# A fused attention and expert kernel: the fourth transpose of gathered rows issued ahead of loads and stores on SyncE

**Profile.** How to read it: one execution, slowest core, us unless ns; L and a number is a source line. 1 busy time by engine, 2 the same in 40 slices (tenths; PEclk the granted TensorE clock), 3 DMA queues, 4 the chain that set the end, 5 groups by cost and what they waited for, 6 DMA issues and landing times. The chain is left out here.

```text
span 9052.5 us, 209386 instructions
## 1 busy us (share of the span) xinstructions
PE 8235.6 (91%) x71268; PEld 4787.8 (53%) x71268; DVE 5760.9 (64%) x11525; ACT 4574.9 (51%) x7066; POOL 3756.1 (41%) x4974
## 2 busy tenths in 40 slices
PE   4465669999999999999999999999999999899999
PEld 3333335555555555555555555555555555467777
DVE  7889986677666666677667666766666665111111
ACT  3466765555555555555555555555555554111111
POOL 0056654444444444444444444444444444111111
PEclk8667669999999999999999999999999999999999
DMA  9952136656666665666666665566666656588886
GB/s 363 340 204 107 61 110 163 162 161 162 165 171 171 166 171 161 163 161 164 164 171 171 169 167 155 158 162 167 172 170 165 169 157 168 137 278 277 275 272 215
DMA packets 1038926, 1644.54 MB, mean 182 GB/s; under 512 B 656456, under 2 KB 676936, under 8 KB 1037904
## 3 DMA queue, kind: packets, MB, share of 16 engines
q1 hardware_dynamic: 944880, 1345.04, 49.4%
q0 software_dynamic: 93152, 287.65, 13.1%
HBM read 1103.63 MB, written 407.16 MB: 167 GB/s over the span
## 5 line engine op out<-in xcount | busy, mean ns | idle before, releaser
L876 PE MATMUL e_y<-e_xt,e_w 128*128 128x512 f16 x14520 | 3525.1, 380 | 113.0 <-DMA e_xt<-e_xg 95.0
L1198 POOL TENSOR_TENSOR a_pl<-a_p,a_ph 128x512 f16<-128x512 f32 x1024 | 1284.5, 1255 | 2622.4 <-ACT a_ph L967 2621.7
L966 ACT ACTIVATE a_p<-a_sc,a_escale 128x512 f32<-128x512 f32 x1882 | 1296.7, 689 | 2111.2 <-PE a_sc L733 2057.1
L1363 DVE TENSOR_REDUCE a_nmax<-a_mx 128x2 f32<-128x512 f32 x2048 | 1402.9, 687 | 1329.6 <-PE a_mx L750 1318.3
L876 PEld LDWEIGHTS e_y<-e_xt,e_w 128*128 128x128 f16 x14520 | 1372.3, 98 | 1500.8 <-issue 134.9
L902 PE MATMUL e_y<-e_w,e_yt 128*128 128x512 f16 x7480 | 1818.7, 379 | 29.2 <-DVE e_yt L1521 17.3
L967 ACT ACTIVATE a_ph<-a_sc,a_escale 128x512 f16<-128x512 f32 x1882 | 1285.3, 683 | 1.9 <-issue 1.8
L902 PEld LDWEIGHTS e_y<-e_w,e_yt 128*128 128x128 f16 x7480 | 705.9, 97 | 788.7 <-DVE e_yt L1521 42.3
L750 PE MATMUL a_mx<-a_ks,a_qs 96*128 96x256 f16 x4096 | 844.6, 290 | 176.2 <-DVE a_nmax L1363 175.0
L1879 PE MATMUL h_y<-h_xt,h_w 128*128 128x256 f16 x6600 | 736.0, 274 | 79.2 <-DMA h_xt<-h_xg 41.8
L733 PE MATMUL a_sc<-a_qs,a_ks 128*128 128x512 f16 x1882 | 740.2, 393 | 66.4 <-ACT a_ph L967 49.6
(11 more groups left out here) (207 smaller groups left out, 10187.5 us busy)
## 6 DMA issues: line engine op xcount, KB each, us to landing
e_w<-w_parts SPq DMA_DIRECT2D x935, 512.0 KB, 3.5
h_w<-w_parts SPq DMA_DIRECT2D x425, 512.0 KB, 6.5
w_parts<-w_parts SPq DMA_DIRECT2D x136, 512.0 KB, 4.5
a_x<-in_x SPq DMA_DIRECT2D x64, 1024.0 KB, 6.3
a_xres<-in_x SPq DMA_DIRECT2D x64, 1024.0 KB, 6.2
out<-a_xres SPq DMA_DIRECT2D x64, 1024.0 KB, 8.2
xn_parts<-a_xhl SPq DMA_DIRECT2D x64, 1024.0 KB, 8.3
xn_parts<-e_xg SPq DMA_DIRECT2D x56, 1024.0 KB, 13.0
```

The source lines that it names most:

```text
L876: last = pe.matmul(Y[:, bank, :], w1r[:, t % RING, h, pw, :], xT[:, px, h, :], start=r == 0, stop=r == 3 * HT - 1)
L966: act.activation(PF[:, q, :], src, ACT.Exp, scale=escale[:, sp_:sp_ + 1])
L1198: pool.tensor_tensor(PL[:, kv % 2, q // 2, q % 2, :], PF[:, q, :], PH[:, kv % 2, q // 2, q % 2, :], ALU.subtract).then_inc(n["p_low"], 1)
L1363: dve.reduce_max(nmax[:, half, kv * G + 2 * gp:kv * G + 2 * gp + 2], MX[:, q % 2, :, :], AX.X, negate=True).then_inc(n["maxed"], 1)
```

**Timings so far.**

| | before |
|---|---|
| time, median of 3 runs (lowest to highest) | 9044.13 us (9042.27 to 9057.07) |
| time of the profiled execution | 9054.23 us |
| span of the profiled execution | 9052.5 us |
| TensorE busy | 8235.6 us (91%) |
| VectorE busy | 5760.9 us (64%) |
| ScalarE busy | 4574.9 us (51%) |
| GpSimd busy | 3756.1 us (41%) |
| mean granted TensorE clock | 0.949 of full speed |

**Computes.**

```python
# x (64, 256, 1024), ctx_512 (64, 256, 256), router_w (8, 1024), w1 (8, 1408, 1024), w2 (8, 1024, 704)
q = layernorm(x)                           # 32 query heads, 8 key and value heads of 32 columns, k = v = ctx_512
x = x + softmax(q @ k.T / sqrt(32)) @ v
xf = layernorm(x).reshape(-1, 1024)        # 16384 tokens
topk_vals, topk_idx = top_k(xf @ router_w.T, 2)
topk_w = softmax(topk_vals)
for each (token, expert) pair:             # 32768 pairs, sorted by expert
    gate, up = split(xf[token] @ w1[expert].T, 2)
    y = (silu(gate) * up) @ w2[expert].T
    x[token] += topk_w * y
```

**Change tried.** In position 7 of a step, `turn_rows(m1, 3)` stood last: behind the load of the next x, the store of x1 and the transfers of the row maxima. It now stands first in that position, ahead of the three. GpSimd's order, all waits and all transfers stay as they are.

```diff
                     if soon and k == 6:
                         turn_rows(m1, 2)
+                    if soon and k == 7:
+                        turn_rows(m1, 3)
                     if k == 7 and on(i + 1):
                         load_x(i + 1)
                     if k == 7 and on(i - 2):
...
                     b, p = mtu(i, k - 1)
                     if k % 2 == 1 and on(b):
                         max_rows(b, p)
-                    if soon and k == 7:
-                        turn_rows(m1, 3)
```

**After the run.**

| | before | after |
|---|---|---|
| time, median (lowest to highest) | 9043.2 us (9038.24 to 9057.07) | 8931.86 us (8930.6 to 8938.39) |
| span of the profiled execution | 9052.5 us | 8930.5 us |
| TensorE busy | 8235.6 us | 8222.2 us |
| idle ahead of the experts' first products | 113.0 us | 0.0 us |

The account below looks back on a forecast made before the run. The prediction took TensorE to bound the kernel where the change acts, waiting 95.0 us for transposed rows: 9044 - 95 + 8 = 8957 us, range 8935 to 9010, with chances 0.88 faster, 0.08 same, 0.04 slower.

Parts of the forecast that it names:

- TensorE bounds the fused part and regularly stands for the transposed rows: Fused part, 55 expert blocks: TensorE's first product stands 95.0 us in all on transposed rows, about 1.7 us a block.
- The rows are late because of SyncE's order, not because of the gather: Block shown: gathered rows there by 4079.6 at the latest; fourth transpose issued at 4087.33, behind load, store and max rows.
- Issued some 7.7 us earlier, four times the mean wait, the transpose is in time: Fourth transpose on SyncE: waiting only for the gather, issued at about 4079.6, so nearly all 95.0 us should go.
- The size: 95 us gone, 8 us given back, 87 us in all: Whole kernel: 9044 us less 95 us of waits for transposed rows, plus 8 us kept back, gives 8957 us.
- The 8 us kept back for waits on VectorE and for busier transfer queues: Allowance of 8 us against the gain, for waits on VectorE at the block's start and busier transfer queues.
- Load of x and store of x1, moved back, cost nothing: SyncE: both move from 4077.11 and 4078.29 to about 4083; used only in the next step, many us later.
- The strongest way to slower, SyncE standing on the gather while the maxima go late: Gather lands 8 us later, max rows 5 us late, scores wait in half the blocks: about 9090 us; slower 0.04.

**Why the prediction was right in direction and short in size.**

The main cause of the 111.3 us: TensorE had stood 113.0 us in all ahead of the first product of the 55 blocks, for the fourth transpose of gathered rows, and stands 0.0 us there after the change. With the change made for odd blocks alone, 65 us went, where those blocks had held 66.7 us of waits. Both the place behind the row maxima and the place behind the two large transfers made the wait: with the transpose moved ahead of the load of x and the store of x1, but left behind the maxima, 68.3 us of it stayed.

- *TensorE bounds the fused part and regularly stands for the transposed rows:* right.
- *The rows are late because of SyncE's order, not because of the gather:* right. Before, the transpose was issued 9.2 us (median) behind its gather's landing, afterwards 0.08 us. The Trainium skill ("Perfetto Trace Analysis", DMA Instruction — HWDGE (DVE, Sync)) says that a transfer's slice starts only once its semaphores are satisfied; the trace agrees, since the hold shows in no row of the transpose itself, whose issue begins at 4087.33 us, but only in the distance to the landing of its gather at 4078.1 us.
- *Issued some 7.7 us earlier, four times the mean wait, the transpose is in time:* right here (the landing of a gather counts from the start of its issue, so in the block that was read it could go 9.2 us earlier), but the step counted the issue alone and not the landing. Issued as early, but behind the load of x and the store of x1, the transpose took 18.1 us to land in place of 4.7, TensorE stood 304.5 us, and the kernel took 9342 us. With the same order and the scatter of the second piece left out it landed after 10.4 us and the kernel took 8945.7 us. So it matters that the change put the transpose ahead of at least one of the two large transfers as well: behind one alone the kernel took 8934.93 or 8936.32 us. The Trainium skill ("DMA: Bandwidth & Descriptors", Issuing engines are not separate DMA queues) says that transfers begun by different engines run on the same 16 DMA engines and interleave; the trace agrees, with 1998 packets of SyncE's queue and 149 of GpSimd's within the 12 us in which the transpose crept.
- *The size: 95 us gone, 8 us given back, 87 us in all:* this is the step that failed, in two of its terms. The idle time of the first products was 113.0 us; 95.0 of it was ended by a named transfer, and the forecast took that part for the whole. The other 18.0 us were seven waits marked "issue", one a block like the 48 named ones, and they went too. And a change in the length of the products themselves was put at nothing, but they took 3506.3 us in place of 3525.1, 18.8 us less; the section on the hardware shows why.
- *The 8 us kept back for waits on VectorE and for busier transfer queues:* right in kind, but about twice as much came back. Between 1450 and 7400 us the waits of TensorE in the kernel after hold two lines on VectorE and one without a named releaser that the kernel before has not in this stretch:

```profile
PE a_mx L750 <- DVE a_nmax L1363: 8.1, 28, 0.5
PE a_sc L733 <- issue: 2.8, 8, 0.7
PE a_mi L823 <- DVE a_cpow L1446: 2.7, 12, 0.3
```

  The spans of the two traced executions are 122.0 us apart: 113.0 us of waits, 18.8 us of shorter products and 7.0 us ahead of the first block, less 16.8 us that came back. The 7.0 us are of that one execution of the kernel before: in all six experiments, the slow one too, TensorE was ready for the first block 4.0 to 6.8 us sooner than in it. So it is in part luck that 9044.1 - 113.0 gives 8931.1 us where 8931.86 was measured: the other terms nearly cancel, and the traced execution of the kernel before, with 9054.23 us, lay 11 us above the median.
- *Load of x and store of x1, moved back, cost nothing:* right. With either put back ahead of the transpose the time stayed within 4.5 us of that of the change, and the intervals overlap.
- *The strongest way to slower, SyncE standing on the gather while the maxima go late:* it did not come. SyncE's waits for gathers rose only from 605.3 us (56 times) to 652.2 us (109 times), and the maxima went out 7.6 us (median) behind the transpose's issue; the scores' waits for them were 10.8 us before and 11.0 us after.

**What to carry to other kernels.**

A queue that issues in order delays whatever stands behind a wait: compare the moment at which a transfer's own inputs are there with the moment of its issue, and put the transfer on which the busiest engine waits ahead of those that have slack. Size the gain by the whole idle time ahead of the waiting instruction, the part without a named releaser included, when the number of waits adds up to one per block. Then look at what else will be on the transfer engines at the new time: a transfer moved forward in time can land later than before if it comes to stand behind large ones and meets another queue's traffic, and one place further back in the same queue, behind the second large transfer as well, cost 400 us here.

**What the runs showed of the hardware.**

Two things had not been expected. A transpose and an adding scatter that share the transfer engines slow each other far beyond the sum of their bytes: with both in flight 1.18 MB took 12 us at 98 GB/s, where transposes alone ran at 225 GB/s; the scatter's landing rose from 8.0 us in the kernel before to 14.4 us, and the transpose's from 10.4, with the scatter left out, to 18.1 us. Why they do so is not shown, and the kernel without the scatter was executed once.

And a wait of TensorE cost more than its own length. In the kernel that took 9342 us, the windows around one wait that ended at 4216 us (length; PE, PEld, DVE, ACT and POOL busy, with counts; granted clock, DMA share, GB/s):

```profile
4186.00:4206.00 20.00, 20.00 (x197) 11.29 (x195) 7.76 (x16) 10.25 (x16) 7.80 (x9) 1.00 1.09 220
...
4206.00:4216.00 10.00, 1.21 (x13) 0.68 (x12) 4.44 (x14) 1.95 (x3) 6.14 (x9) 0.76 1.14 120
4216.00:4226.00 10.00, 10.00 (x36) 4.23 (x37) 5.31 (x18) 2.26 (x4) 5.59 (x6) 0.73 1.06 261
```

```profile
4228.00:4248.00 20.00, 20.00 (x160) 11.01 (x159) 14.42 (x33) 11.47 (x19) 5.40 (x16) 1.00 0.36 117
```

The granted clock was 1.00, the level of 2.4 GHz, until TensorE stood for 8.8 us; over the 10 us after that it was 0.73, a mean of the levels of 1.2 and 2.4 GHz, and from 4228 us on 1.00 again. The first products of this kernel took 3585.2 us in place of 3525.1: 60.1 us, which with the 191.5 us of longer waits make 251.6 us, and the span of its traced execution was 251.3 us longer. In the kernel before, behind its one wait of 4.7 us, the same is seen:

```profile
4334.80:4344.00 9.20, 9.20 (x32) 3.80 (x33) 5.65 (x16) 1.27 (x3) 8.55 (x12) 0.68 0.99 206
```

Its step lasted 120.8 us from the end of that wait to the next readiness, where steps behind waits of 0.5 to 1.5 us lasted 117.9 us. Block by block, 18.5 of the 18.8 us by which the first products became shorter with the change lie in twelve blocks of the kernel before, those in which the granted clock over the 10 us behind the wait was 0.70 to 0.83; behind the waits of the other 43 it was 1.00. And with the transpose ahead of the load and the store but behind the maxima, where 68.3 us of shorter waits stayed, the first products took 3508.1 us. So nearly all of the 18.8 us goes with this clock: it is a cost of the waits that stands in no idle time.
